# Gram products of one side in one run instead of two

### What does this kernel compute?

```python
e = stack([tbl_f[ids[:, f]] for f in range(26)], axis=1)         # 2048 x 26 x 128
combined = concatenate([dense[:, None, :], e], axis=1)           # 2048 x 27 x 128
inter = einsum('bnd,bmd->bnm', combined, combined)[:, triu_i, triu_j]   # 2048 x 351
h = concatenate([dense, inter, dense], axis=1)                   # 2048 x 607
h = maximum(h @ W_top1 + b_top1, 0)                              # 512
h = maximum(h @ W_top2 + b_top2, 0)                              # 256
y = h @ W_top3
```

### What was edited?

On TensorE alone, instructions change places. In the loop's step the two halves of the previous step's second side, which stood before and behind the second piece of the first hot lot, both stand before it. The two halves of the first side, which stood in the middle of layer 2 of one side each, stand together behind layer 2 of side 0 and before the transposes of cold group (1, 2); layer 2 of side 1 follows those in one run. Step 0 has no layers; there only the transposes of group (1, 2) between the halves move behind them.

```diff
                 hot_piece(i, 0)
                 if not first:
                     products(b, 1, 0)
+                    products(b, 1, 1)
                 hot_piece(i, 1)
-                if not first:
-                    products(b, 1, 1)
                 transpose_group(i, 0, 0)
...
                 transpose_group(i, 1, 1)
                 if not first:
                     layer2(b, 0, range(M1 // 2))
-                products(i, 0, 0)
                 if not first:
                     layer2(b, 0, range(M1 // 2, M1))
+                products(i, 0, 0)
+                products(i, 0, 1)
                 transpose_group(i, 1, 2)
                 if not first:
-                    layer2(b, 1, range(M1 // 2))
-                products(i, 0, 1)
-                if not first:
-                    layer2(b, 1, range(M1 // 2, M1))
+                    layer2(b, 1, range(M1))
                 transpose_group(i, 1, 3)
```

### Where does the old version spend its time?

How to read it: one execution, slowest core, us unless ns; L and a number is a source line. 1 busy time by engine, 2 the same in 40 slices (tenths; PEclk the granted TensorE clock), 3 DMA queues, 4 the chain that set the end, 5 groups by cost and what they waited for, 6 DMA issues and landing times.

```text
span 374.5 us, 13367 instructions
## 1 busy us (share of the span) xinstructions
PE 334.3 (89%) x6048; PEld 306.3 (82%) x6048; DVE 222.6 (59%) x271; ACT 155.4 (41%) x246; POOL 261.2 (70%) x280
## 2 busy tenths in 40 slices
PE   0478887999989999999999999999999996999875
PEld 0478776998889978988899989998898875999774
DVE  3979954934669248934597448914795441950321
ACT  3376232654145443554246432643155520454321
POOL 6778777777777777777777777777777777777000
PEclk9998899999999999999999999999999996999999
DMA  6996223322324212322334213331343213111000
GB/s 236 371 367 205 78 74 110 100 79 72 72 92 115 73 49 96 107 84 63 77 112 100 63 56 106 97 92 55 71 128 83 69 50 56 49 56 49 9 4 0
DMA packets 19235, 35.81 MB, mean 96 GB/s; under 512 B 6672, under 2 KB 9104, under 8 KB 19216
## 3 DMA queue, kind: packets, MB, share of 16 engines
q0 software_dynamic: 8704, 17.84, 17.9%
q1 hardware_dynamic: 10512, 17.72, 14.7%
HBM read 35.53 MB, written 0.01 MB: 95 GB/s over the span
## 4 chain that ended last, share of the span: by engine, by line
PE 70%; POOL 11%; issue 9%; ACT 5%; DVE 2%; DMA 2%; SPq 0%; DVEq 0%
PE bankT L308 33%; PE gram L339 12%; POOL rows L286 11%; PE bankH L361 8%; PE bankT L324 6%; PE bankH L370 5%; PE bankH L359 3%; ACT featT L484 2%; ACT featT L496 2%; DVE onehot L608 2%; DMA ids_wide<-in_hot_ids 1%; PE bankT L404 1%; ACT arena L513 1%; PE bankH L397 1%; PE gram L397 1%
## 5 line engine op out<-in xcount | busy, mean ns | idle before, releaser
L286 POOL DMA_INDIRECT rows<-in_tbl,idx x272 | 260.3, 957 | 84.4 <-issue 82.0
L608 DVE TENSOR_TENSOR onehot<-ids_wide,row_no 128x2048 fp32r<-128x2048 int32 (+1 forms) x72 | 170.2, 2402 | 74.6 <-PE bankT L308 69.0
L308 PE MATMUL bankT<-onehot,table_high 128*128 128x256 f32 x608 | 157.7, 297 | 18.5 <-DVE table_low L590 14.1
L308 PE MATMUL bankT<-onehot,table_low 128*128 128x256 f32 x608 | 153.4, 290 | 1.8 <-issue 1.8
L308 PEld LDWEIGHTS bankT<-onehot,table_high 128*128 128x128 f32 x608 | 120.9, 199 | 21.3 <-issue 21.0
L308 PEld LDWEIGHTS bankT<-onehot,table_low 128*128 128x128 f32 x608 | 121.3, 199 | 0.0
L484 ACT COPY featT<-bankT 128x512 f32<-128x512 f32 (+1 forms) x80 | 83.4, 1094 | 40.7 <-PE bankT L324 40.7
L496 ACT COPY featT<-bankT 128x256 f32<-128x256 f32 (+1 forms) x80 | 43.8, 669 | 119.4 <-PE bankT L308 62.2
L339 PEld LDWEIGHTS gram<-featT 128*32 128x32 f32 x4096 | 46.4, 109 | 27.9 <-issue 24.5
L339 PE MATMUL gram<-featT 128*32 128x26 f32 x4096 | 56.2, 195 | 13.7 <-issue 8.9
L614 DVE STREAM_TRANSPOSE arena<-gram 128x832 f32<-128x832 f32 x16 | 16.8, 1047 | 60.2 <-PE gram L339 60.2
(11 more groups left out here) (39 smaller groups left out, 86.3 us busy)
## 6 DMA issues: line engine op xcount, KB each, us to landing
ids_wide<-in_hot_ids SPq DMA_DIRECT2D x32, 256.0 KB, 3.3
rows<-in_tbl,idx POOLq DMA_INDIRECT x272, 3.0
arena<-in_tbl SPq DMA_DIRECT2D x7, 512.0 KB, 6.5
arena<-in_tbl SPq DMA_DIRECT2D x2, 640.0 KB, 6.8
dense_in<-in_dense SPq DMA_DIRECT2D x8, 128.0 KB, 2.4
ids_wide<-in_hot_ids SPq DMA_DIRECT2D x8, 128.0 KB
wp<-in_w_pairs SPq DMA_DIRECT2D x1, 768.0 KB, 6.4
w2s<-in_w SPq DMA_DIRECT2D x1, 512.0 KB, 6.9
```

The source lines that it names most:

```text
L286: nc.gpsimd.indirect_dma_start(rows[side][:, slot, :], None, cold[slot][:, :], bass.IndirectOffsetOnAxis(ap=idx[:, i * SIDES + side, slot: ...
L308: last = nc.tensor.matmul(o, table[h][x][:, c, :], onehot[n % RING][:, at:at + SB], start=not begun, stop=c == CH[h] - 1 and x == 1, skip_ ...
L608: nc.vector.tensor_tensor(made, given, row_no_of(h0, chunks).broadcast_to(shape), ALU.is_equal)\
```

### How fast was the old version?

| | |
|---|---|
| time, median of 3 runs | 374.6 us (371.48 to 378.27) |
| profiled execution, its own time | 376.35 us |
| its span in the profile | 374.5 us |
| TensorE matmul busy | 334.3 us (89%), 6048 matmuls |
| GpSimd busy | 261.2 us (70%) |
| VectorE busy | 222.6 us (59%) |
| ScalarE busy | 155.4 us (41%) |
| mean granted TensorE clock | 0.98 |

### What was predicted before the run?

TensorE was taken to bound the kernel, GpSimd's row gathers close behind. Only the last step's saving counts: -0.8 + 0.4 us, within a microsecond of nothing, hence 374.5 us, range 370.5 to 379.5; within 2%: 0.84.

### Faster or slower?

New time over old: 1.059, so slower.

The changed kernel takes 395.4 us in the median (393.2 to 396.3, 4 runs) against 376.4 us (371.5 to 378.3, 4 runs): the ratio is 1.059, 95% interval 1.0485 to 1.0695. The ratio is that of fast runs alone, which before were the two of 371.5 and 374.6 us, the other two being over 1.5% slower than the fastest. The profiled execution took 396.26 us, with a span of 394.5 us.

A forecast was written before the change was run, and what follows sets the result against it.

The forecast's parts named there:

- The sum for a step: Last step: -0.8 us from joining both sides, +0.4 us new wait for VectorE's one-hot buffer; within a microsecond of nothing.
- It ends slower if long runs of products outrun their instructions: Gram products: 0.75 us stall in each of 14 joined runs, 374.6 + 10.5 = 385 us; slower by over 2%: 0.11.
- the slow piece of the last step: First gram piece of the last step: only if its slowness goes away does time end well under the old; faster: 0.05.
- The saving of 0.3 to 0.5 us per side: Gram runs, each step: 128 products take 2.02 us, could take 1.33 at tail pace; joining saves below 1 us per step.
- The new wait for VectorE: Third lot of 32 matmuls, each step: second one-hot buffer released 1.8 us later, so TensorE waits 0.4 us.
- That time saved on TensorE is lost again to the gathers: Steps 1 to 6: savings go into waiting for gathered rows; only the last step's count, at most some 4 us.
- costs the whole: Steps 1 to 6: time added on TensorE lengthens the kernel by its full amount.

### Why was the prediction wrong?

The prediction was no change, 374.5 us with a range of 370.5 to 379.5; the kernel took 395.4 us, 5.9% longer.

**The main cause.** In steps 2 to 7 an earlier step's results go to memory as one store of 128 pieces of 8 bytes. In the changed kernel TensorE stands idle 2.5 to 3.7 us later for 0.7 to 1.6 us, waiting for nothing that the profile shows, and then takes only a few gram products at a time. Before, that moment fell in most steps on the second one-hot piece, whose matmuls follow each other every 0.12 us, and no gap shows there; in the changed kernel it falls into the run of gram products, which takes a record every 14 ns. The second side's run takes 5.9 to 7.6 us in steps 2 to 7 instead of 3.7, and TensorE's clock drops to 1.2 GHz in the wake of most of these stalls. With the stores issued some 14 us later in the step, everything else on TensorE as changed, the kernel took 374.8 us against 375.7 before, a ratio of 0.997 (0.993 to 1.001), and these runs took 3.6 to 3.9 us: the whole loss is gone.

**Where the 20 us of span lie.** The second side's runs of steps 2 to 7 sum to 40.7 us, 17.5 above six of 3.87, the usual length with the stores moved away; before, the two disturbed steps (2 and 7) were 2.3 and 4.8 us above, so the runs explain 10.4. The 16 one-hot matmuls behind them, in part at half clock, take 17.2 us instead of six times 2.1, 4.6 more, of which the old kernel had 1.6 in its last step: 3.0. From the last transposes to the end it is 25.5 instead of 22.5 us: 3.0. The remaining 3.6 us, in steps 0 and 1 (where the first side's joined run stops for 1.28 us, which its halves did not) and in small waits, were not itemized.

**Both halves of the change do it.** Joining the second side alone gave +3.7% (389.2 against 373.8 us): the one-hot piece that used to cover the stall no longer stands there. Joining the first side alone gave +2.5% (385.4 against 375.7): VectorE is free earlier, and the store leaves about 1.1 us earlier in the step, which moves the stall from the one-hot piece into the halves.

**The step that failed.** The sum for a step had two terms, 0.8 us saved by joining and 0.4 us of new waiting for VectorE; that a run moved into the microseconds behind the store would stall stood in it at nothing, and the second side's runs alone lost 17.5 us there, against 7.1 before. The one sentence that allowed for stalls, "It ends slower if long runs of products outrun their instructions", named the right symptom with the wrong mechanism and the wrong price. I took the stalls of step 0 and the tail as a property of long runs, at 0.75 us each and 0.11 in chance, and the slow piece of the last step as an accident that might go away. From step 2 on a run of 256 has no such limit: the first side's joined run took 3.5 us in a steady step of the changed kernel, and the second side's 3.9 with the store elsewhere. The stalls of step 0 and the tail are of another kind: they were still there with the store moved (0.81 and 1.98 us), and before they stood next to a packet of 0.02 MB on the instruction queue q8 (one between 46.5 and 49 us, one between 354.8 and 356.5), as did the stop of 1.28 us in step 1 of the changed kernel; that these packets cause them is not shown. The clue was in the old trace: in its last step the store goes out at 307.09 and the gram piece stops at 309.09 with 2.64 us of "issue". I read that wait's length, and did not look at what had been sent off 2 us before. Nor did my price hold the half clock, and the time was therefore beyond even the 385 us of that sentence.

**The saving of 0.3 to 0.5 us per side** is not there either: two halves of the first side took 2.02 + 1.64 = 3.66 us, the joined run 3.5 to 4.1. The tail's quicker pace, from which I had worked it out, does not come from the length of the run: single halves of 128 took 1.28 us as well, once GpSimd had issued its last gather.

**The new wait for VectorE** of 0.4 us per step was right in place but too large: with the store moved, the second half of the third lot begins 0.30 to 0.39 us behind the matmul before it in steps 2 to 7, where it was 0.12 before, a wait of 0.2 to 0.3 us.

**That time saved on TensorE is lost again to the gathers** held as far as it was tried. With the stores out of the old kernel's loop its slow gram pieces go, and the time stays (ratio 0.9996, 0.996 to 1.0033), since TensorE then waits for gathered rows four times, 1.41 us the longest. That time added on TensorE "costs the whole" held too: the span grew by 20 us while the gathers ended where they did.

**What stays open.** Why TensorE stands idle behind a store of 1 KB is not shown. The gathers are held up in the same microseconds: between 308 and 311 us of the old kernel 55 of their packets filled 63.3% of the DMA engines' time, about 0.55 us each, against 166 packets and 18.0% between 300 and 307 us, about 0.12 us each. The Trainium skill, "DMA: Bandwidth & Descriptors", section "Specifications", says that transfers below 512 bytes are read, modified and written; no run here used larger pieces for the store, so that its size is the reason was not tried.

### What carries over to other kernels?

Before moving instructions on the engine that bounds a kernel, look at what its stalls follow in time, on every queue: a stall marked "issue" with nothing behind it can still be tied to a transfer issued 2 to 4 us earlier. Work that takes many short instructions is sensitive to such a moment, work with few long ones covers it; and a change of order on one engine also moves the moment, here because VectorE came to its results 1.1 us sooner. To see whether a stall belongs to the run or to the moment, move the suspected transfer and leave the run alone.

### What was not expected of the hardware?

- A store of 1 KB, 8 bytes to a partition, was in most cases followed in 2.0 to 3.8 us by a stop of TensorE's instructions of 0.7 to 2.6 us where a run of gram products stood there; in the same time the DMA share is 0.75 to 0.95 (0.83 at 41 GB/s in the old kernel's last step, where it was 0.28 at 54 GB/s just before).
- Gram products went faster once GpSimd had issued its last gather: 128 records in 1.28 us in the last step before (at 346.31), against 1.6 to 2.0 us in the steps.
- In the stalls of the loop the half clock came behind the stall, not ahead of it.
